# A graph layer's adjacency build: the third bf16 part of the weighted one-hots moved from VectorE to ScalarE

**Profiler page.** How to read it: one execution, slowest core, us unless ns; L and a number is a source line. 1 busy time by engine, 2 the same in 40 slices (tenths; PEclk the granted TensorE clock), 3 DMA queues, 4 the chain that set the end, 5 groups by cost and what they waited for, 6 DMA issues and landing times.

```text
span 740.7 us, 13930 instructions
## 1 busy us (share of the span) xinstructions
PE 642.3 (87%) x4497; PEld 574.3 (78%) x4497; DVE 573.6 (77%) x1121; ACT 337.7 (46%) x718; POOL 245.2 (33%) x195
## 2 busy tenths in 40 slices
PE   2998999999999999971266899999999999999993
PEld 2977777777877777750045899999999999999993
DVE  3599999999946565548873968979797979889761
ACT  2521111111153433323003758778695858686741
POOL 4400000000000000010031474776758594957661
PEclk9699999999999999985556999999999999999997
DMA  8800000000001110125023564776858676776711
GB/s 239 230 1 1 0 0 0 0 0 0 1 1 34 50 52 31 55 86 197 0 72 119 172 199 164 240 240 191 264 183 269 212 220 222 256 232 217 225 21 22
DMA packets 43933, 87.37 MB, mean 118 GB/s; under 512 B 2509, under 2 KB 2672, under 8 KB 43907
## 3 DMA queue, kind: packets, MB, share of 16 engines
q1 hardware_dynamic: 40367, 80.80, 33.5%
q0 software_dynamic: 3072, 6.13, 3.8%
q10 hardware_dynamic: 468, 0.10, 0.1%
HBM read 78.85 MB, written 8.18 MB: 118 GB/s over the span
## 4 chain that ended last, share of the span: by engine, by line
PE 51%; DVE 20%; issue 11%; DMA 7%; ACT 5%; POOL 4%; DVEq 1%; SPq 0%; ACTq 0%; POOLq 0%
PE bank L777 11%; PE bank L543 8%; PE bank L778 8%; PE bank L571 6%; DMA xg<-xn_rows,token 6%; PE bank L653 5%; DVE pre L1453 3%; PE bank L595 2%; PE bank L586 2%; DVE hid L1428 2%; ACT parts L987 2%; DVE parts L1415 2%; POOL parts L462 1%; POOL xg L448 1%; DMA raw_qk<-in_L_mix_W_qkv_dram 1%
## 5 line engine op out<-in xcount | busy, mean ns | idle before, releaser
L987 ACT ACTIVATE parts<-raw 128x512 fp32r<-128x512 f32 x256 | 142.4, 618 | 33.4 <-PE bank L778 30.7
L777 PE MATMUL bank<-xgT,parts 128*128 128x376 f32 x512 | 151.6, 339 | 3.2 <-DVE pre L1453 1.9
L777 PE MATMUL bank<-hid,parts 128*128 128x376 f32 x512 | 152.1, 338 | 1.3 <-DVE pre L1453 1.3
L778 PE MATMUL bank<-xgT,parts 128*128 128x256 f32 x512 | 144.0, 281 | 0.0
L778 PE MATMUL bank<-hid,parts 128*128 128x256 f32 x512 | 143.9, 281 | 0.0
L1415 DVE TENSOR_TENSOR parts<-raw,parts 128x512 fp32r<-128x512 f32 x122 | 115.2, 967 | 13.8 <-ACT parts L987 13.8
L460 POOL TENSOR_TENSOR parts<-raw,parts 128x512 fp32r<-128x512 f32 x61 | 88.7, 1454 | 109.2 <-ACT parts L987 109.0
L777 PEld LDWEIGHTS bank<-xgT,parts 128*128 128x128 f32 x512 | 97.3, 190 | 4.2 <-DVE pre L1453 2.4
L425 POOL MEMSET lower_e<- 125x64 f32 x1 | 0.2, 156 | 302.1 <-DVE stats L1289 302.1
L777 PEld LDWEIGHTS bank<-hid,parts 128*128 128x128 f32 x512 | 96.2, 188 | 3.7 <-DVE pre L1453 3.1
L462 POOL TENSOR_TENSOR parts<-raw,parts 128x512 fp32r<-128x512 f32 x61 | 98.9, 1621 | 0.0
(11 more groups left out here) (246 smaller groups left out, 922.1 us busy)
## 6 DMA issues: line engine op xcount, KB each, us to landing
raw<-in_L_ffn_w_dram SPq DMA_DIRECT2D x64, 1024.0 KB, 5.2
out_dram<-X SPq DMA_DIRECT2D x10, 250.0 KB
xn_rows<-xn_t SPq DMA_DIRECT2D x10, 250.0 KB
X<-in_x_dram SPq DMA_DIRECT2D x1, 2240.0 KB
raw_qk<-in_L_mix_W_qkv_dram SPq DMA_DIRECT2D x1, 2048.0 KB, 8.8
raw_g<-in_L_gnn_W_dram SPq DMA_DIRECT2D x1, 1024.0 KB, 18.1
Wv<-in_L_mix_W_qkv_dram SPq DMA_DIRECT2D x1, 1024.0 KB, 21.4
Wo<-in_L_mix_W_out_dram SPq DMA_DIRECT2D x1, 1024.0 KB, 21.3
```

What stands on the lines that cost most here:

```text
L777: mm(ps[:, 0:2 * SLOTS], parts[:, slot, 0, row, cols], moving, start=start, stop=False, skip_group_check=True)
L778: return mm(ps[:, 0:WIDE], parts[:, slot, 1, row, cols], moving[:, 0:WIDE], start=False, stop=stop, skip_group_check=True)
L987: av(parts[:, c % WR, 0, j, :], raw[:, c % WR, j, :], ACT.Copy).then_inc(w_hi_ready, 1)
```

**Old kernel.**

| | before |
| --- | --- |
| median of three runs | 743.32 us |
| profiled execution, its time | 742.43 us |
| span of its profile | 740.7 us |
| TensorE busy over the span | 642.3 us (87%) |
| VectorE busy | 573.6 us (77%) |
| ScalarE busy | 337.7 us (46%) |
| TensorE busy from 150 to 200 us | 47.35 of 50 us |
| VectorE busy from 150 to 200 us | 49.42 of 50 us |
| ScalarE busy from 150 to 200 us | 8.33 of 50 us |
| granted TensorE clock from 150 to 200 us | 1.00 |

**Computes.**

```python
xn = layernorm(x)
h = xn @ gnn_W.T
msgs = h[src] * edge_weight[:, None]
agg = segment_sum(msgs, dst)                 # then leaky with alpha
x = x + leaky(agg) + linear_attention(xn)    # k', q' = elu(..) + 1
x = x + experts(layernorm(x))                # top 2 of 8, limited capacity
```

**Change tried.** VectorE's multiplication makes two of the three weighted parts, over 1024 elements in place of 1536. ScalarE makes the third, in four scaled copies of 128x128 for each group, with a per-partition f32 scale. TensorE waits for both before a group. ScalarE's loop over the tiles is unrolled, the copies of groups 0, 1 and 2 stand ahead of its first tile, and the other groups' copies stand between its former instructions at fixed places.

```diff
-        col_w = graph("col_w", [P, G, GC, 3, 2], BF16)
+        col_w = graph("col_w", [P, G, GC, 2, 2], BF16)
+        col_third = graph("col_third", [P, G, GC, 2], BF16)
+        col_low = graph("col_low", [P, G, GC])
...
                 pe.wait_ge(src_ready, gi + 1)
+                pe.wait_ge(src_low_ready, gi + 1)
...
-            with act.Fori(0, T) as i:
+            def source_low(gi):
+                if gi < G:
+                    act.wait_ge(src1h_ready, gi + 1)
+                    for j in range(GC):
+                        last = av(src_w[:, gi % RING, j, 2, :], src1h[:, gi % RING, j, :], ACT.Copy, scale=col_low[:, gi, j:j + 1])
+                    last.then_inc(src_low_ready, 1)
+
+            act.wait_ge(low_made, 1)
+            for s in range(3):
+                source_low(s)
+            for i in range(T):
+                low = lambda s: source_low(i * GPI + s)
                 act.wait_ge(xnT_out, i + 1)
                 av(xnT[:], PT[:, 0:KD * TP].rearrange("p (k t) -> p k t", k=KD), ACT.Copy).then_inc(xnT_ready, 1)
+                low(3)
                 act.wait_ge(k_out, i + 1)
                 av(k_min[:], PB[0:TP, 0:NF], ACT.Relu, scale=-1.0).then_inc(kmin_ready, 1)
                 act.wait_ge(kmin_ready, i + 1)
                 av(k_exp[:], k_min[:], ACT.Exp, scale=-1.0).then_inc(kexp_ready, 1)
+                low(4)
+                low(5)
                 act.wait_ge(h_out, i + 1)
-                av(H_hi[:, ds(i, 1), :].rearrange("p a d -> p (a d)"), PA[0:TP, :], ACT.Copy).then_inc(h_ready, 1)
+                av(H_hi[:, i, :], PA[0:TP, :], ACT.Copy).then_inc(h_ready, 1)
+                low(6)
+                low(7)
                 act.wait_ge(q_out, i + 1)
                 av(q_min[:], PB[:, 0:2 * TP], ACT.Relu, scale=-1.0).then_inc(qmin_ready, 1)
                 act.wait_ge(qmin_ready, i + 1)
                 av(q_exp[:], q_min[:], ACT.Exp, scale=-1.0).then_inc(qexp_ready, 1)
+                low(8)
+                if i < T - 1:
+                    low(9)
+                    low(10)
...
-                return v.tensor_tensor(src_w[:, slot].rearrange("p c w (r j) -> p c w r j", j=2),
-                                       bc(src1h[:, slot].rearrange("p c (r j) -> p c r j", j=2).unsqueeze(2), [P, GC, 3, P // 2, 2]),
-                                       bc(col_w[:, ds(gi, 1)].rearrange("p a c w j -> p (a c) w j").unsqueeze(3), [P, GC, 3, P // 2, 2]), ALU.mult)
+                return v.tensor_tensor(src_w[:, slot, :, 0:2].rearrange("p c w (r j) -> p c w r j", j=2),
+                                       bc(src1h[:, slot].rearrange("p c (r j) -> p c r j", j=2).unsqueeze(2), [P, GC, 2, P // 2, 2]),
+                                       bc(col_w[:, ds(gi, 1)].rearrange("p a c w j -> p (a c) w j").unsqueeze(3), [P, GC, 2, P // 2, 2]), ALU.mult)
...
-            w_of(v.tensor_tensor(part(2), twice(rest), part(1), ALU.subtract))
+            v.tensor_tensor(col_low[:].rearrange("p g c -> p (g c)"), rest, part(1)[:, :, 0], ALU.subtract).then_inc(low_made, 1)
+            w_of(v.tensor_tensor(col_third[:].rearrange("p g c j -> p (g c) j"), twice(rest), part(1), ALU.subtract))
```

More of the change, by code:

```diff
@@ L285, in gps_layer @@
         qexp_ready = sem("qexp_ready"); qt_ready = sem("qt_ready"); kv_out = sem("kv_out")
+        low_made = sem("low_made"); src_low_ready = sem("src_low_ready")
         w_step = sem("w_step"); src1h_ready = sem("src1h_ready"); src_ready = sem("src_ready"); grp_out = sem("grp_out")
@@ L1118, in weighted, with weighted_low @@
             def weighted(gi, slot):
-                return v.tensor_tensor(src_w[:, slot].rearrange("p c w (r j) -> p c w r j", j=2),
-                                       bc(src1h[:, slot].rearrange("p c (r j) -> p c r j", j=2).unsqueeze(2), [P, GC, 3, P // 2, 2]),
-                                       bc(col_w[:, ds(gi, 1)].rearrange("p a c w j -> p (a c) w j").unsqueeze(3), [P, GC, 3, P // 2, 2]), ALU.mult)
+                return v.tensor_tensor(src_w[:, slot, :, 0:2].rearrange("p c w (r j) -> p c w r j", j=2),
+                                       bc(src1h[:, slot].rearrange("p c (r j) -> p c r j", j=2).unsqueeze(2), [P, GC, 2, P // 2, 2]),
+                                       bc(col_w[:, ds(gi, 1)].rearrange("p a c w j -> p (a c) w j").unsqueeze(3), [P, GC, 2, P // 2, 2]), ALU.mult)
+            def weighted_low(gi, slot):
+                return v.tensor_tensor(src_w[:, slot, :, 2].rearrange("p c (r j) -> p c r j", j=2),
+                                       src1h[:, slot].rearrange("p c (r j) -> p c r j", j=2),
+                                       bc(col_third[:, ds(gi, 1)].rearrange("p a c j -> p (a c) j").unsqueeze(2), [P, GC, P // 2, 2]), ALU.mult)
             def sources(gi, s):
@@ L1219, in _ @@
                         weighted(gi, 0)
+                        weighted_low(gi, 0)
                         keys_of(gen_key16[:], 0).then_inc(gen_step, 1)
```

**Forecast.** VectorE and TensorE were taken to bound the tiles together. Nine turns about 0.85 us longer (7.7 us) plus some 2 us at the start gave near +9.5 us: 752.5 us, range 746 to 758.

**After the run.** The edit cost 2.6% of the run time.

The kernel with the change takes 761.86 us, the median of four runs between 760.63 and 762.02, against 743.51 us before on the same chip: a ratio of 1.0257, 95% interval 1.0235 to 1.0279. That is 18.3 us slower. The span of the profiled execution grew by 18.2 us, from 740.7 to 758.9. The forecast was 752.5 us.

A forecast was written before the change was run, and what follows sets the result against it.

The forecast's parts named there:

- What VectorE saves: VectorE's multiplication per group: 0.69 us for 1024 elements, 0.27 saved, about 2.1 per tile; little reaches the end.
- The place of the copies: ScalarE at each tile turn: copies of groups 9 and 10 stand ahead of the next tile's xnT copy, delaying the projection.
- The size of the wait: Each tile turn: one-hot at 173.93 us, plus 1.0 and 0.59, delays the projection from 174.75; about 0.85 us longer.
- The term for the copies: ScalarE, per group: four copies estimated at 1.0 us, from 0.28 for one 128x128 and 0.9 for four 64x64.
- The clock: TensorE behind each turn's wait: said to be full and unable to catch up; no time given for a lower clock.
- The stages after the tiles are unchanged: Stages behind the tile loop: claimed no change in time.
- The start: Ahead of the first tile's xnT copy on ScalarE: three groups' copies add some 2 us.
- The sum: Whole kernel: nine turns make 7.7 us, the start some 2 more, together near +9.5 us.
- The other side: Tile turns: ScalarE's order costs nothing, nine turns each 0.27 us or more shorter, near 740 us; chance of faster 0.11.

**Why the prediction was right in direction and wrong in size.**

The prediction said slower, 752.5 us with a range of 746 to 758. Measured were 761.86 us against 743.51 before, 18.3 us slower, outside the range. The main cause is the one it named: ScalarE's new copies stand ahead of its copy of xnT, for which TensorE waits. The step that failed is what happens behind that wait: the prediction priced the wait alone and put nothing for TensorE's clock, which fell behind three of the nine turns and cost 5.0 us there. It also took the wait itself too short, 0.85 us in place of 1.09. A turn here is the passage from the start of one tile's projection (`Wcat` by `xnT` on TensorE) to that of the next.

**What VectorE saves.** Predicted were 0.69 us for two parts, so 2.1 us less work for VectorE per tile, of which 0.27 us would be gained at each turn. Measured were 0.685 us for the multiplication. In a kernel in which VectorE made two parts, nobody the third, and ScalarE was as before, a turn took 16.51 us where it took 16.74: 0.24 us gained. VectorE's busy time per tile fell by 1.7 us, from 16.54 to 14.85; the 1.45 us by which the turn did not fall became idle time of VectorE, most of it waits for TensorE. This step held.

**The place of the copies, the main cause.** The prediction said that the copies of the group that is three ahead stand in ScalarE's program order ahead of the next tile's xnT copy, that they need a one-hot which VectorE makes only after xnT is ready for copying, and that the projection on TensorE would wait. That is what happened, and it is the main cause of the slowdown. With these four copies alone (those of a tile's third group) moved behind the xnT copy, all others in place and of the same length, the kernel took 745.92 us, 3.2 above the kernel before timed beside it in place of 18.3. Each turn after the first took 16.51 us in place of 17.84 or 19.5, and the projection had no wait for xnT there.

**The size of the wait.** Predicted was 0.85 us per turn, with 1.0 us for four copies. Its terms (one-hot done at 173.93 us, 1.0 for the copies, 0.59 for xnT) add up to 175.52 us, where it said 175.55 or so; that is 0.77 us behind the 174.75 at which the projection had begun, and not 0.85. Measured were 1.09: the four copies took 1.28 us, and xnT's copy began 1.18 us behind their start. From the end of the one-hot to the projection it took 1.83 us (170.50 to 172.33), where the prediction had 1.59. The term for the copies was taken from a 128x128 copy of 0.28 us that had no scale from memory; the new ones, with a scale for each partition, take 0.386 us. The Trainium skill, "ScalarE: Activation LUTs", section "What ACT_TABLE_LOAD costs", gives 186 ns and 0.833 ns per element for an activation, 93 ns more for each operand that is a pointer to one value per partition, and an overlap of 93 ns between activations that follow each other. By its figures a copy of 128 elements with a scale pointer takes 386 ns (an estimate: 186 + 93 + 107) and one comes each 293 ns. The trace agrees: the median of 324 copies is 386 ns, and twelve in a row took 3.61 us.

**The clock, the step that failed.** The prediction let TensorE run at full speed behind its wait. "The stages after the tiles are unchanged" held, but inside the tiles three of the nine turns, after TensorE had waited 0.65 and then 1.11 us, were followed by a stretch of some 4 us in which the granted clock averaged about 0.6 of 2.4 GHz (most of it at 1.2 GHz). They cost 1.67 us more each, 5.0 us together. With 20 small matmuls put into TensorE's waits at each turn, and nothing else changed, every turn took 17.83 to 17.85 us, the clock stayed at 1.00 through the tiles, and the kernel took 756.37 us, 13.7 above the kernel before in place of 18.3. The 5.0 us are about half of the 9.4 by which the forecast fell short. The Trainium skill, "TensorE: Matmul & The Clock Gate", section "Part 1: The HAM clock gate", says that the halved clock is the engine's state when it is idle, that recent activity lifts it, and that how many matmuls run slowly differs from run to run of one kernel. In the trace of the changed kernel the number differs even from turn to turn: behind equal waits the clock was 1.00 at six turns and fell at three.

**The start.** Predicted were 2 us for the twelve copies ahead of the first xnT copy. The first projection started 1.3 us later in the changed kernel. In two other kernels with the same twelve copies, those with the third group's copies moved and with TensorE's waits filled, it started 2.1 and 1.8 us later; there TensorE's set-up had run at a lower clock, and the copies began at 38.38 and 38.07 us in place of 37.34. In the changed kernel the first turn was 3.1 us longer as well. Of these 3.1, 2.4 went with the clock: the projections of the first two tiles were 20.24 us apart, against 17.84 in the kernel with TensorE's waits filled, where the first tile ran at a clock of 1.00. (The 20 matmuls filled in at the turn into the second tile do not set its length: xnT still came last there, after a wait of 0.44 us.) In the changed kernel the clock was 0.50 from 38.3 to 46.4 us, after TensorE had been idle for 5.7 us. But the kernel in which nobody made the third part, and which has none of ScalarE's copies, was also at 0.50 from 38.3 to 42 us, so that a slow first tile isn't the copies' doing alone. How much of the 2.4 us belongs to the change stays open.

**The sum.** Predicted: 9 x 0.85 + 2 = 9.6 us. Measured: 8 x 1.09 = 8.7 for eight turns and 0.7 for the first, 5.0 for three slow stretches, 2.4 for the first tile's clock, 1.3 for the start: 18.1 of the 18.2 us. The turns' waits by themselves make half of the loss (9.4 us), a lower clock 7.4 us, of which the 2.4 us of the first tile may in part be there without the change. This is one profiled execution of each kernel.

**The other side.** The strongest way to a gain was said to be that ScalarE's order costs nothing and each turn gains 0.27 us, near 740 us. A kernel whose copies stand behind the xnT copies, but for those of the very first group, came out so: 741.63 us, a turn of 16.51. The rival was sized well; it needed another order of the instructions than the change has.

**What to carry to other kernels.**

Work that is given to an engine with idle time is placed in that engine's program order, and its price is what stands behind it: look for the first instruction behind it that another engine waits for, and ask whether the new work waits for something later than that instruction does. Here four copies of 0.39 us each per tile, on an engine that was busy 17% of the time in this stage, cost about 15 us by standing one instruction too early. And when a new wait falls on TensorE in a stage where it was never idle for long, price it twice: once as the wait, and once as a chance that the matmuls behind it run at the lower clock.

**What the runs showed that was not expected.**

- Equal waits of TensorE (1.11 us, with 0.65 us ahead of the group before it) were followed by a clock of 1.00 in six turns and by a stretch at about 0.6 in three, in one execution. The wait's length alone does not say which. In the kernel before, with one wait of 0.88 or 0.89 us at a turn, the clock was 1.00 from 58 to 189 us.
- Much the same is seen at the start: in the kernel with the third group's copies moved TensorE waited 1.79 us for the first xnT and ran at 0.50 from 42 to 47 us; in the one with filled waits, which has the same instructions in its first tile, it waited 1.80 us and ran at 1.00.
- Over the set-up the six executions fall in two kinds. The clock from 22 to 30 us was 0.57 to 0.67 in three and 1.00 in the other three; those at 1.00 had TensorE's set-up done some 5 to 6 us earlier and then, after TensorE had waited 5.7 to 5.9 us for VectorE's normalized `x`, had 0.50 from 38.3 to 42 us. Where no twelve copies stand ahead of the first xnT copy, the first projection gained nothing by the earlier set-up: it started at 40.38 and 40.57 us, against 40.38 in the kernel before. The kernel before and the changed kernel are of different kinds, so part of their difference in the first tile can be of this origin.
